# Three products of zeros at the head of TensorE's program, on a tile cleared first

### What is the reference?

```python
x = _layernorm(x + _L0_attn_ref(x, L0_attn_filt))            # a long causal filter along the rows
x = _layernorm(x + _L0_xattn_ref(x, ctx_768, ...))           # cross attention, 16 heads of 64, low-rank terms
x = _layernorm(x + _L0_ffn_ref(x, ...))                      # 8 experts, the best 2 of each row
x = _layernorm(x + _L1_attn_ref(x, ...))                     # Mamba: convolution, scan over 16 states, gate
x = _layernorm(x + _L1_xattn_ref(x, ctx_768, ctx_768, ...))  # cross attention, 16 heads of 16
x = _layernorm(x + _L1_ffn_ref(x, ...))                      # three tree-routed nets, then attention
return x
```

### What was edited?

GpSimd clears `selT` as the first of the five pieces instead of as the fourth. TensorE's program opens with a wait for that clear and for the bank of sequence 0's filter, and then multiplies the cleared tile with itself three times into that bank: 128 columns of weights, 256 moving columns, float32. Nothing reads the results; the first product of the filter overwrites them. The waits of all other pieces stay as they are.

```diff
-            for n, piece in enumerate((low[32:64], low[64:128, DI:], Sel48[:], selT[:], nsel[:])):
+            for n, piece in enumerate((selT[:], low[32:64], low[64:128, DI:], Sel48[:], nsel[:])):
                 nc.gpsimd.memset(piece, 0.0).then_inc(padded, 1)
                 po.wait_ge(padded, n + 1)
...
+            pe.wait_ge(padded, 1)
+            pe.wait_ge(free_of("A", 0, "conv"), 1)
+            for _ in range(3):
+                mm(bank("A", 0, "conv")[:, 0:T], selT[:, 0:P], selT[:], start=True, stop=True)
+
             parts = {("Z", 0): pe_Z()}
```

### What does the profiler show before the change?

The page is one execution under the profiler, slowest core; times in us unless marked ns, Lnnn a source line. Parts: engine busy times, 40 slices in busy tenths (PEclk is TensorE's granted clock), DMA queues, the critical chain, the costliest instruction groups (busy, mean ns, idle before and its releaser), DMA issues.

```text
span 1408.9 us, 19809 instructions
## 1 busy us (share of the span) xinstructions
PE 1235.7 (88%) x6832; PEld 955.0 (68%) x6832; DVE 1057.1 (75%) x1655; ACT 813.1 (58%) x2396; POOL 546.6 (39%) x407
## 2 busy tenths in 40 slices
PE   8997966687898999999999999899999879869787
PEld 5653745565576776777788778677878658557465
DVE  2400478898898979998999899989999798993301
ACT  1523285466667577675668765767566755742521
POOL 2100016435535264534463465445334545542200
PEclk9998987778898999999999999899999989979889
DMA  9433420100110111222320221222322132022221
GB/s 259 124 92 123 143 62 15 60 0 15 48 52 15 61 44 49 67 74 75 106 69 31 91 85 59 71 87 64 98 67 91 34 104 90 12 97 90 68 88 39
DMA packets 72449, 102.93 MB, mean 73 GB/s; under 512 B 16360, under 2 KB 56840, under 8 KB 72352
## 3 DMA queue, kind: packets, MB, share of 16 engines
q1 hardware_dynamic: 72352, 101.68, 23.4%
HBM read 89.71 MB, written 11.94 MB: 72 GB/s over the span
## 4 chain that ended last, share of the span: by engine, by line
PE 56%; DVE 22%; issue 10%; DMA 4%; ACT 4%; POOL 2%; SPq 1%; DVEq 0%; POOLq 0%; ACTq 0%
PE ps L1581 8%; PE ps L1592 6%; DVE hs L1127 4%; PE ps L1431 4%; PE ps L1405 4%; PE ps L1348 3%; PE ps L1320 3%; DVE hs L1119 3%; DVE hs L1134 3%; PE ps L1488 2%; PE ps L1594 2%; DVE xs L1082 2%; DMA v_all<-Stage 2%; PE ps L1449 2%; PE ps L1515 1%
## 5 line engine op out<-in xcount | busy, mean ns | idle before, releaser
L599 POOL TENSOR_TENSOR acc<-acc,hs 128x512 f32<-128x512 f32 x256 | 325.1, 1290 | 439.4 <-DVE hs L1127 433.2
L1127 DVE TENSOR_TENSOR_SCAN hs<-dA,hs 128x1024 f32<-128x1024 f32 x128 | 303.3, 2369 | 0.2
L811 ACT ACTIVATE dA<-dt,Aneg 128x255 f32<-128x255 f32 x512 | 217.1, 503 | 77.7 <-DVE hs L1127 69.0
L1581 PE MATMUL ps<-x5T,FW 128*128 128x256 f32 x768 | 200.2, 393 | 5.9 <-DVE hs L1134 2.0
L1581 PEld LDWEIGHTS ps<-x5T,FW 128*128 128x128 f32 x768 | 136.7, 197 | 41.7 <-issue 9.2
L1134 DVE TENSOR_TENSOR hs<-hs,ps 128x1024 f32<-128x1024 f32 x128 | 155.7, 1216 | 2.8
L1119 DVE TENSOR_TENSOR hs<-dtx,ps 128x1024 f32<-128x1024 f32 x128 | 153.4, 1198 | 5.1 <-POOL acc L599 2.9
L538 POOL TENSOR_TENSOR rstd<-var,half 128x2 f32<-128x2 f32 (+1 forms) x48 | 46.6, 972 | 244.9 <-DVE var L918 244.0
L871 ACT ACTIVATE hid<-ps,Cols 128x256 f32<-128x256 f32 x192 | 80.0, 474 | 77.0 <-PE ps L1582 76.6
L1592 PE MATMUL ps<-hid,FW 128*128 128x256 f32 x512 | 116.5, 380 | 5.9 <-issue 5.1
L1592 PEld LDWEIGHTS ps<-hid,FW 128*128 128x128 f32 x512 | 95.5, 190 | 20.5 <-issue 8.4
(11 more groups left out here) (214 smaller groups left out, 2404.9 us busy)
## 6 DMA issues: line engine op xcount, KB each, us to landing
FW<-in_fw SPq DMA_DIRECT2D x48, 1024.0 KB, 5.3
FW<-in_w SPq DMA_DIRECT2D x16, 1024.0 KB, 5.3
Kc<-k_all SPq DMA_DIRECT2D x7, 480.0 KB, 3.6
V<-v_all SPq DMA_DIRECT2D x7, 480.0 KB, 4.3
v_all<-Stage SPq DMA_DIRECT2D x14, 232.0 KB
k_all<-Stage SPq DMA_DIRECT2D x12, 240.0 KB
out_dram<-Rs SPq DMA_DIRECT2D x8, 256.0 KB, 2.3
V<-v_all SPq DMA_DIRECT2D x8, 240.0 KB, 3.0
```

The source lines that it names most:

```text
L599: nc.gpsimd.tensor_tensor(a2, a2, hs[:, (NS * b + n) % 3, 2 * h:2 * h + 2], ALU.add).then_inc(added, 1)
L811: last = nc.scalar.activation(dA[:, n % 2, m, 1:T], d[:, m, 1:T], ACT.Exp, scale=Aneg[:, m, n:n + 1])
L1127: vec.tensor_tensor_scan(h1, dA[:, n % 2].rearrange("p m t -> p (m t)"), h1, 0.0, ALU.mult, ALU.add)\
L1581: mm(h, FW1[:, k, m * P:(m + 1) * P], x5T[:, k], start=k == 0, stop=False)
```

### How fast was the old version?

| | before |
|---|---|
| median of 3 runs | 1415.23 us (1415.12 to 1417.21) |
| profiled execution | 1410.97 us |
| its span, first to last instruction | 1408.9 us |
| mean granted TensorE clock | 0.929 |
| busy share: TensorE, its weight loads, VectorE, ScalarE, GpSimd | 88%, 68%, 75%, 58%, 39% |
| chain that ended last: TensorE, VectorE, issue, DMA, ScalarE, GpSimd | 56%, 22%, 10%, 4%, 4%, 2% |

### What was predicted before the run?

The prediction took the kernel's start to be bound by its loads, not TensorE; its terms summed to 0 us on the path that sets the end, so it forecast 1415.0 us, no change, range 1410.5 to 1418.5.

### Faster or slower?

The edit hardly moved the run time (+0.36%).

| | before | after |
|---|---|---|
| median | 1413.97 us (1411.19 to 1417.21, 8 runs) | 1418.9 us (1416.3 to 1421.57, 8 runs) |
| profiled execution, and its span | 1410.97, 1408.9 us | 1416.3, 1414.3 us |
| mean granted clock in the page | 0.929 | 0.919 |
| instructions | 19809 | 19822 |

The ratio is 1.0036, with a 95% interval of 1.0021 to 1.0052: slower by about 5 us. TensorE is busy for 1234.7 us after and for 1235.7 before.

The account below looks back on a forecast made before the run.

Parts of the forecast that it names:

- The sum on the path that sets the end is 0 us.: Over the whole kernel, the change adds 0 us to the path that sets the end; chance 0.65 within 0.2%.
- Zeros from 1.9 to 4.9 us, holding the filter back by 0.1 us.: At TensorE's start, zeros fill waiting time; 0.1 us delay to the first real product, against 1.7 us of slack.
- Earlier work would end earlier, and the wait for the context then grows.: Before the context lands at about 20 us, the reason given for doubting the 4.9 us saving.
- A quick rate at 20 us would save 4.9 us: Products behind the context load: 1.6 us on sixteen, up to 3.3 on 32, giving 1410.3 us; doubted, faster 0.2.
- Granted clock 1.00 at 28 and at 39 us: The same sixteen TensorE products take 3.40 us at 28 us and 1.78 at 39, though both clock readings are 1.00.
- the way to slower: Later low-clock stretches shift, mean clock falls 0.929 to 0.925; 3.4 us on the chain's TensorE part, 1418.6 us; slower 0.15.
- The range, 1410.5 to 1418.5 us.: Whole kernel: the forecast's range around 1415.0 us, no change.

Follow-up runs that it names:

- zeros until the context landed: The changed kernel with seven more products of zeros between the merge products and the wait for the context; 1410.89 us, ratio 0.9959 to the kernel before.

### Why was the prediction wrong?

**The cause of the measured outcome.** The change puts 13 instructions at the head of TensorE's program; that, and not the zeros, makes the kernel slower. With 13 instructions of fulfilled waits in place of the products the kernel took 1420.54 us against 1415.04 for the kernel before (1.0033, interval 1.0018 to 1.0048); the changed kernel beside it took 1421.68 (1.0040). With GpSimd's clears in the new order and nothing added to TensorE it took 1415.75 against 1416.12 (0.9988). Nor is it an early rise of TensorE's clock: with the waits the clock first rose at 34.0 us in the profiled execution (33.4 before), and the mean granted clock of all executions went from 0.917 to 0.931, like that of the kernel before beside it (0.919 to 0.932); in the changed kernel it was 0.916 to 0.921 in 31 of 32 executions. With the products moved to the end of TensorE's program, the stores described next were as quick as before; its time, 1416.24 us against 1415.36, decides nothing, because in that comparison the changed kernel itself took 1416.42.

**How it acts, as far as the traces show.** Stage Z stores keys to k_all, eight stores in a row (from 105 to 117 us in the kernel before), with stores of values to v_all ahead of them and behind; ScalarE waits for each to land. An instruction fetch of 16,384 bytes, one packet of 0.95 to 1.7 us on the instruction queue, falls among the k_all stores at about 113 us. With 13 more instructions at the head of TensorE's program it moves from 0.4 to 1.2 us after the issue of the sixth of these stores to 0.0 to 0.4 us before it. Then the seventh is issued 3.0 to 3.6 us after the sixth instead of 1.4, and the eighth 0.7 us behind the seventh instead of about 3 us. In the six profiled kernels where these two were issued less than 1 us apart, the last three v_all stores on the chain took 20.0 to 21.0 us; in the four where they were 2.9 us or more apart, 17.7 to 17.8. The fetch is not the only way there: in one of the six, with zeros until the context landed, it came 8.1 us before the sixth store, and the two stores were 0.8 us apart. Between 121.6 and 137 us the kernel before had no packet of 2 KB over 200 ns (they take 84), the changed one 23.

Packets of this size on a queue of their own agree with the Trainium skill, "Runtime: NRT & Kernel Launch", section "Instruction fetch mechanics", which has blocks of 16 KiB and a DMA queue that the sequencer drives. It calls the cost of crossing a block mostly hidden; here a fetch in another place went with 2.3 us more in three stores on the chain. Why two k_all stores close together go with slow stores behind them is not shown, and no run moved the fetch or the stores alone. The k_all packets have 480 bytes, and the Trainium skill, "DMA: Bandwidth & Descriptors", section "Specifications", says that transfers under 512 bytes go by read-modify-write; no run here tests that.

**What stays open.** From the first v_all store at about 95 us to the ScalarE piece behind the last, the profiled executions take 52.3 to 53.6 us in the five with 13 instructions more at the head and 50.4 to 51.3 us in the four without: about 2.3 us. The ratios of those five comparisons are 1.0036, 1.0026, 1.0004, 1.0033 and 1.0040, in the mean 1.0028, or 4 us; those without have 0.9988, 1.0009 and 1.0005. So some 1.7 us of the mean are not located in a trace, and why one comparison gave 1.0004 is open. The five profiled executions were each quicker than their kernel's median, by 0.5 to 5.8 us, so a typical execution may lose more than they show. Single executions of one program spread over 8 to 9 us; among the profiled ones of kernels with none or 13 instructions more, the context landed at 20.1 to 24.2 us and the clock first rose for good at 32 to 38 us. A profiled execution alone does not carry a 2 us verdict.

**Step by step.**

- *"The sum on the path that sets the end is 0 us."* This step failed. It counted what TensorE, GpSimd and the loads do and when, and there it was right: the load of the context still ended the stretch (20.25 us against 20.08), and the clears' order alone measured 0.9988. But it gave the 13 added instructions no term of their own, and these alone, doing nothing, measured 5.5 us. They are loaded by DMA, beside the stores on the chain; the page before had the instruction queue's 55 packets and 0.90 MB, and the chain had 4% DMA.
- *Zeros from 1.9 to 4.9 us, holding the filter back by 0.1 us.* They ran from 1.88 to 4.81. In the first profiled execution the filter began 0.36 us later, at 5.15 instead of 4.79, but at the quick rate, and ended 1.0 us earlier. That was not the rule: in the two other profiled executions of the changed kernel the clock rose only at 7.8 and 7.1 us, and the filter's first product took 1.19 us, as before:

```profile
5.03 1.19 PE L1306 MATMUL ps<-Rs,Toep 128*128 128x256 f32 x2 [0.22 <-DMA ident<-in_ident_in]
```

- *"Earlier work would end earlier, and the wait for the context then grows."* Right. The wait grew from 1.7 to 5.5 us, and the 32 products behind it took 7.01 us against 7.00. The quick rate that came with the zeros was gone by 11.5 us.
- *A quick rate at 20 us would save 4.9 us: 3.3 on the 32 products behind the context, 1.6 on the next 16.* With zeros until the context landed the kernel took 1410.89 us against 1416.12, 5.2 us less. The sum came close, the terms only in part: the 32 saved 3.2 us (3.76 against 7.00), the 16 only 0.4 (3.01 against 3.40 on the chain), and the products around them about 1 us more. The slow stores are in that total too, so its closeness to 4.9 is partly luck.
- *Granted clock 1.00 at 28 and at 39 us, and a mean falling to 0.925 as the way to slower.* That took the column at its word. These rows give a stretch, its length, the busy time and number of TensorE's records, the granted clock, DMA share and GB/s, first before, then after:

```profile
2.00:4.00 2.00, 0.00 (x0) 1.00 0.69 207
...
20.00:28.00 8.00, 7.78 (x37) 1.00 1.04 256
...
36.00:40.00 4.00, 4.00 (x23) 1.00 1.11 228
```

```profile
2.00:4.00 2.00, 2.00 (x5) 1.00 0.79 222
...
20.00:28.00 8.00, 7.62 (x36) 0.50 1.04 247
...
36.00:40.00 4.00, 4.00 (x20) 1.00 1.13 256
```

The same products take the same time from 20 to 28 us under 1.00 and under 0.50. The column stands at 1.00 until the first step on record, which before is a rise at 33.4 us and after a rise at 4.7 us; so the low level, 1.2 GHz, from the start to 33.4 us is missing in before's mean. Counted at 0.50, those 33.4 of 1408.9 us take 0.012 off 0.929 and leave 0.917; the 4.7 us after, counted likewise, leave 0.917 of 0.919. Between these two executions the mean did not fall. The low level at the start agrees with the Trainium skill, "TensorE: Matmul & The Clock Gate", section "What's actually happening", by which the throttled state is the default. The prediction's way to slower thus named nearly the measured time, 1418.6 us, for a reason that did not occur: that it came close is luck.

- *The range, 1410.5 to 1418.5 us.* The median, 1418.9, lies just above it, and so does 1418.6, the prediction's own way to slower.

### What carries over to other kernels?

Instructions that do nothing on their own engine can still cost time: here 13 of them at the head of TensorE's program went with an instruction fetch in another place, other gaps between stores, and about 4 us in the mean of five comparisons. A change that adds instructions is tested against the same number of instructions that do nothing, and against the same instructions at the end of the program, beside the changed kernel on the same chip. An early rise of TensorE's clock was worth nothing here when it ended before the data landed that the critical work waits for.

### What did the runs show of the hardware?

- The granted-clock column reads 1.00 up to the first recorded step, whatever the level is; durations tell (0.43 us a record of 128x256 at the low level, 0.22 at 2.4 GHz).
- In the changed kernel the clock rose at 4.7 us, behind 2.8 us of zeros on 128 rows, in one profiled execution, and at 7.8 and 7.1 us in two others. Without zeros it rose at 7.8 us in one of two profiled executions of the kernel before, and at 33.4 us in the other. In each of the four executions with a rise before 8 us it fell again by 11.6 us, while products on 32 rows ran without a gap. With more zeros on 128 rows from 16.5 us on, in another kernel, it rose at 19.7 us.
- A store of 116 rows of 2 KB to v_all keeps about four DMA engines busy (share 0.26 of 16 from 121.6 to 137 us) at 84 ns a packet, and the stores follow one another every 2.33 us. In the changed kernel, with single packets of 0.2 to 0.5 us among them, they follow every 2.3 to 3.0 us.
- A fetch of 16 KB of instructions took 0.95 to 1.7 us in one packet among the k_all stores. In the changed kernel it stood 0.3 us ahead of the sixth store, whose issue took 1.68 us instead of 0.36.
